# Two input loads issued from ScalarE's queue instead of SyncE's

**Profile.** How to read it: one execution, slowest core, us unless ns; L and a number is a source line. 1 busy time by engine, 2 the same in 40 slices (tenths; PEclk the granted TensorE clock), 3 DMA queues, 4 the chain that set the end, 5 groups by cost and what they waited for, 6 DMA issues and landing times.

```text
span 71.9 us, 882 instructions; the slowest of 8 cores (70.6 to 72.1 us)
## 1 busy us (share of the span) xinstructions
PE 45.8 (64%) x214; PEld 37.7 (52%) x214; DVE 59.3 (82%) x158; ACT 37.4 (52%) x83; POOL 36.4 (51%) x49
## 2 busy tenths in 40 slices
PE   0200041000199799499399979979999999999400
PEld 0200020000198598188188868668998778778200
DVE  4472999999999999999979699296560999999960
ACT  5340259979957622987998950824026990000000
POOL 4040401899829920409805993999400799940000
PEclk9999999999999999999999999999999999999998
DMA  0879999999999971000000000000000000000025
GB/s 1 175 163 304 330 313 305 308 210 346 323 363 287 351 271 66 0 5 0 0 0 0 9 0 0 0 0 5 0 0 0 0 5 0 0 0 0 0 101 190
DMA packets 2597, 7.96 MB, mean 111 GB/s; under 512 B 416, under 2 KB 544, under 8 KB 2464
## 3 DMA queue, kind: packets, MB, share of 16 engines
q1 hardware_dynamic: 2592, 7.91, 35.6%
HBM read 7.39 MB, written 0.52 MB: 110 GB/s over the span
## 4 chain that ended last, share of the span: by engine, by line
DVE 33%; PE 26%; issue 12%; ACT 9%; DMA 8%; POOL 5%; DVEq 2%; SPq 1%; POOLq 0%; ACTq 0%
PE ps L918 10%; DVE f L247 9%; DMA k_all<-k_dram 8%; PE ps L956 5%; PE ps L951 5%; PE ps L950 5%; DVE f L331 4%; POOL f L748 3%; DVE ps L308 3%; DVE ps L315 3%; ACT ps L602 2%; ACT L700 2%; DVE eu L263 2%; DVEq L53 2%; DVE ps L359 1%
## 5 line engine op out<-in xcount | busy, mean ns | idle before, releaser
L918 PE MATMUL ps<-w,wa 128*128 128x256 f32 x64 | 14.8, 384 | 0.0
L918 PEld LDWEIGHTS ps<-w,wa 128*128 128x128 f32 x64 | 11.9, 190 | 1.4
L247 DVE TENSOR_TENSOR_SCAN f<-ps,g 128x256 f32<-128x256 f32 x16 | 10.7, 678 | 0.0
L453 DVE SCALAR_TENSOR_TENSOR eu<-ps,cw,eu 128x512 f32<-128x512 f32 x16 | 10.6, 743 | 0.0
L763 POOL TENSOR_TENSOR wb_lo<-wb,wb_hi 128x512 fp32r<-128x512 f32 x8 | 10.2, 1284 | 0.0
L853 PE MATMUL ps<-cond,w 128*128 128x256 f32 x32 | 9.1, 436 | 0.0
L842 PE MATMUL ps<-ga,cond 128*128 128x136 f32 x16 | 3.3, 334 | 8.8 <-POOL cond L759 8.4
L842 PEld LDWEIGHTS ps<-ga,cond 128*128 128x128 f32 x16 | 2.7, 225 | 9.9 <-POOL cond L759 9.1
L736 POOL TENSOR_TENSOR g<-g,k_all 128x256 f32<-128x256 f32 x4 | 3.2, 795 | 9.3 <-ACT g L578 9.2
L742 POOL TENSOR_TENSOR euv<-eu,k_all 128x256 f32<-128x256 f32 x8 | 5.8, 724 | 3.6 <-ACT eu L582 3.6
L853 PEld LDWEIGHTS ps<-cond,w 128*128 128x128 f32 x32 | 6.9, 227 | 1.0
(11 more groups left out here) (99 smaller groups left out, 101.9 us busy)
## 6 DMA issues: line engine op xcount, KB each, us to landing
wb<-wb_dram SPq DMA_DIRECT2D x4, 512.0 KB, 14.6
wa<-wa_dram SPq DMA_DIRECT2D x4, 512.0 KB, 18.5
w<-w_dram SPq DMA_DIRECT2D x1, 1024.0 KB, 11.3
far_k<-far_dram SPq DMA_DIRECT2D x1, 512.0 KB, 7.1
x_sb<-x_dram SPq DMA_DIRECT2D x1, 512.0 KB, 8.0
out_dram<-eu SPq DMA_DIRECT2D x2, 256.0 KB, 2.1
k_all<-k_dram SPq DMA_DIRECT2D x1, 384.0 KB, 5.5
ga<-ga_dram SPq DMA_DIRECT2D x1, 272.0 KB, 8.2
```

The lines of the kernel that those rows point to most:

```text
L247: scan = V.tensor_tensor_scan(f[:, s, a, :], col(dec, s).broadcast_to([P, NEAR]), g[:, ct, a, 0:NEAR], 0.0, ALU.mult, ALU.add)
L453: add = V.scalar_tensor_tensor(y_sb[:, t, :], ps[:, out_banks[n % 8], :], cw[:, 1, t, e:e + 1], y_sb[:, t, :], ALU.mult, ALU.add)
L918: mm = MM(ht_ps[:, e // 2, (e % 2) * NEAR:(e % 2 + 1) * NEAR], wa[:, k, e * RANK1:(e + 1) * RANK1], cond1[:, k, :], start=k == 0 and e % 2 ...
```

**Starting point.**

| | before |
|---|---|
| time, median of 3 runs | 74.23 us (73.79 to 74.7) |
| the profiled execution: time | 73.94 us |
| the profiled execution: span of the page | 71.9 us (cores 70.6 to 72.1) |
| VectorE busy | 59.3 us (82%) |
| TensorE busy | 45.8 us (64%) |
| chain that ended last: VectorE, TensorE, DMA | 33%, 26%, 8% |
| HBM read | 7.39 MB |

**Computes.**

```python
ek  = exp(min(k, 30));  ekv = ek * k            # here v is k
a_t = a_{t-1} * decay + ekv_t                   # forward in time, and the same backward
b_t = b_{t-1} * decay + ek_t
euk = exp(min(u + k, 30))
cond = sigmoid(x) * (nf + nb - ekv + euk * k) / max(df + db - ek + euk, 1e-8) * (0.8 + 0.2 * tf)
x = x + ffn0(cond0(x, k))       # dense 512x512 plus 8 low-rank experts, top 2
x = x + ffn1(cond1(x, k))       # 8 experts of rank 128, top 2
return x                        # 4 x 512 x 512, float32
```

**Patch.** The load of `k`'s blocks 1 to 3 (384 KB) and that of `x` (512 KB) move from SyncE's instruction list to ScalarE's. On ScalarE the load of `k` stands ahead of the load of the activation table, and that of `x` behind it. All else stays.

```diff
         @block.sync
         def _(sp):
             sp.dma_start(k_all[:, 0:HEAD + NEAR], k_d[:, 0:HEAD + NEAR]).then_inc(k_in[0], 16)
-            sp.dma_start(k_all[:, HEAD + NEAR:], k_d[:, HEAD + NEAR:]).then_inc(k_in[1], 16)
             sp.dma_start(far_k[:], far_d).then_inc(far_in, 16)
-            sp.dma_start(x_sb[:], x_d).then_inc(x_in, 16)
             sp.dma_start(ga[:], ga_d).then_inc(ga_in, 16)
             sp.dma_start(w0[:], w0_d).then_inc(w0_in, 16)
...
         @block.scalar
         def _(act):
             A = nc.scalar.activation
+            nc.scalar.dma_start(k_all[:, HEAD + NEAR:], k_d[:, HEAD + NEAR:]).then_inc(k_in[1], 16)
             nc.scalar.preload_act_table_set("natural_log_exp_and_others")
+            nc.scalar.dma_start(x_sb[:], x_d).then_inc(x_in, 16)
```

**Estimate beforehand.** The loads of k were taken to bound the kernel's start: 72.1 - 0.4 = 71.7 us of span plus 1.8 gave about 73.6 us, or 73.8 from the median of 74.23; predicted 73.7 us, 72.6 to 75.0.

**After the run.** The edit cost 2.7% of the run time.

The kernel takes 76.16 us after the change (75.80 to 76.42, 4 runs) and 74.06 us before (73.79 to 74.70, 4 runs): a ratio of 1.027, with a 95% interval of 1.019 to 1.035. It is slower for certain; that it is slower by more than 2% is likely, not certain. The profiled execution took 76.42 us.

What follows compares the result with a forecast made beforehand.

Steps and rivals of the forecast that it cites:

- VectorE idles 1.47 us for blocks 1 to 3 on the slowest core: At the start on core 1, VectorE idles 1.47 us until k's blocks 1 to 3 land at 6.9 us.
- that wait goes to the end one for one: From second scan to end: core 0 is there at 5.99 us, core 1 at about 7.48; spans differ by 1.5 us.
- Blocks 1 to 3 are issued 0.44 us sooner: At the start, ScalarE issues k's blocks 1 to 3 at about 0.73 us, not 1.17 us, so 0.44 us sooner.
- the gain of 0.4 us on the slowest core: On core 1, blocks 1 to 3 come some 0.4 us sooner, cutting the slowest span from 72.1 to 71.7 us.
- ScalarE is free for its first activation in time: Table load ends at about 2.4 us; after issuing x, ScalarE is free at about 2.9, before the first block at 3.1.
- The first block may land later: Blocks 1 to 3 run beside the first block; 0.67 us of lateness, seen on core 4, costs nothing with a 1.47 us wait.
- The strongest way to a slower time: Sharing with far_k holds blocks 1 to 3 back some 1.3 us, to about 8 us on the slowest core: 75.4 us.
- `x` comes sooner or as before, and nothing waits for it: The load of x, issued from ScalarE, arrives sooner or as before, and nothing waits for it.
- The sum: Slowest span 72.1 - 0.4 = 71.7 us, plus 1.8 us between span and time, given as about 73.6 us.

**Why the prediction was wrong.**

The main cause of the measured outcome: with two queues at work from the start, the small load that everything waits for, `k`'s first block, takes turns packet by packet with the bulk of the other queue. It was used at 3.00 to 3.77 us before the change and at 3.89 to 6.88 us after it, and every core then ran 67.5 to 67.7 us to its end. On every core 109 to 126 of the 128 rows of blocks 1 to 3 had started by the time the last row of the first block was in, against 0 to 21 before. Issuing the same two loads from ScalarE 1.3 us later, so that none of the rows of blocks 1 to 3 started before the first block was in, put the first block back to 3.13 to 3.50 us on all cores; giving the second queue rows of 1 KB in place of 3 KB put it at 3.24 to 4.05 us. (Both kernels then got blocks 1 to 3 late instead, and took 79.55 and 78.77 us.)

The steps of the prediction, one by one:

- VectorE idles 1.47 us for blocks 1 to 3 on the slowest core, and that wait goes to the end one for one: right. The wait went, and each us of lateness at the start appeared in the span.
- Blocks 1 to 3 are issued 0.44 us sooner: right as to the issue (0.74 in place of 1.17 us), and on no core did VectorE wait for them any more. But the gain of 0.4 us on the slowest core did not come: on core 7, the slowest after the change, they landed 6.4 us after their issue, at about 7.1 us, where core 1, the slowest before, had them at 6.9. The wait vanished there because VectorE itself came late. On core 1, an early core after the change, they did come sooner, at about 4.8 us.
- ScalarE is free for its first activation in time: right, its issues ended at 1.62 us and its table load at 2.45, before the first block was in on any core. The issue of `x` didn't wait for the table load, as I had thought it would.
- The first block may land later, by some 0.67 us as one core shows already, which costs nothing on a core with a wait of 1.47 us: this is the step that failed. It was the right mechanism with the wrong size: the lateness was 0.6 to 3.9 us core for core, and on the slowest core the first block was used 3.87 us later than on the slowest core before. Of this the wait that vanished paid 1.47 us and 0.09 us of overlap with the end of the scan; 2.31 us were left. I had taken an accidental lateness from a kernel with one queue as the measure for what a second queue would do; on that core all rows of the first block had started by 2.6 us, as on most of the others, and none of blocks 1 to 3, so no sharing had made it late. A part of the size could have been had from the row lengths: in turns of one packet, 128 rows of 1.1 KB let 128 rows of 3 KB past them, that is all of blocks 1 to 3, 384 KB. At the 393 GB/s that one core alone moved from 2.5 to 4 us after the change, this is an estimate of 1.0 us; a core alone was 1.37 us late, and the earlier one of each two neighbouring cores of eight 0.6 to 1.1. The rest, on the late cores, no row of the kernel before shows.
- The strongest way to a slower time is that `far_k` holds blocks 1 to 3 back to about 8 us: the wrong victim, as VectorE did not wait for those blocks on any core. Where both loads were issued later, they were held back, by `far_k` and the weights behind it: their first rows started only at 5.4 to 6.1 us, when `far_k` was nearly through, and they were used at 11.0 to 12.4 us.
- `x` comes sooner or as before, and nothing waits for it: right that nothing waited for it, but it was not harmless. With `x` alone moved to ScalarE the kernel took 76.41 us.
- The sum: 71.7 us of span and 1.8 us are 73.5 us, not about 73.6; the slip changes nothing.

The loss has two parts. With the kernel on one core alone the change cost 1.26 us (72.27 to 73.53 us), where no other core is at work. On eight cores it cost 2.1 us (74.06 to 76.16), since the late one of each two neighbouring cores loses a further 1.5 to 2.8 us on the first block (5.50 to 6.88 us against 3.89 to 4.06), and the slowest core is a late one. Before the change the other cores cost as well (a span of 70.5 us alone, 72.1 for the slowest of eight), but on the slowest cores at blocks 1 to 3; with two queues they cost at the first block, where there is no slack. That the late cores need other cores was shown by the run on one core; what they contend for was not.

On the turns, the Trainium skill, "DMA: Bandwidth & Descriptors", section "Queues, rings and completion order", says that each DMA engine serves its queues in rotation, a packet at a time. The trace agrees as to the rotation, with 41 packets of one queue to 43 of the other in half a us; what the profile counts as a packet was one row of 1.1, 3 or about 8 KB. How many rows make one turn wasn't measured. The same page, section "Issuing engines are not separate DMA queues", says that several issuing engines save only the time to issue; here 0.43 us of issue were saved, and the order of the loads was lost for it.

**What to carry to other kernels.**

A queue is an order, and here the order was worth more than the issue time: one queue for all loads, at 74.06 us, was faster than every split tried (75.84 to 79.55 us). When one small load gates all that follows, let it stand first in a single queue, and look twice before putting bulk beside it on another; here a load that nobody needed yet did as much harm as one that was waited for. Where two queues must share, compare their row lengths: in these runs the queue with the short rows got the small part of the bytes, whichever of the two was urgent.

**What was not expected of the hardware.**

Of each two neighbouring cores (0 and 1, 2 and 3, 4 and 5, 6 and 7) exactly one was late, with a span of 73.0 us or more against 71.7 at most, in all four executions of the kernel after the change (late cores 0, 2, 4, 7; 0, 3, 5, 6; 0, 3, 4, 7; 1, 3, 5, 6), and which one changed from run to run. The early one moved more at first: from 2.5 to 4 us the early cores moved 342 to 376 GB/s and the late ones 244 to 286, where a core alone moved 393. From 4 to 7 us the eight cores moved 170 to 197 GB/s each, so that two neighbours together moved no more than the core alone, 400.

In the profiled execution the first block's first row started at 2.3 us on the late cores, and at 1.7 to 1.8 on the early ones as on all before the change; the last started at 5.0 to 6.4 us on the late ones and by 3.6 us on the early ones. The last rows lag most: on core 7, 111 of the 128 had started by 4 us and 126 by 5 us; the last started after 6 us, when 65 rows of 4 KB of the loads behind, `far_k` and `x`, had started ahead of it. Why those few rows came so late was not measured.

On cores that come in twos, the Trainium skill, "HBM Reference", section "Specifications (TRN2)", says that the two cores of an HBM domain share its bandwidth. The late and early cores here fit it, but no run here shows that it is the memory which they share.
